# Reordering a pipelined step: vector and scalar work of the relational stage, and a router step taken out

**Profile.** One profiled execution on the slowest core, in us unless ns is written; L12 is line 12 of the kernel. 1 busy time (PEld: TensorE's weight loads), 2 busy tenths in 40 slices (PEclk: granted clock), 3 DMA queues, 4 the chain that ended last, 5 costly groups with the idle time before them and its releaser, 6 DMA issues. The chain is left out here.

```text
span 1387.9 us, 22286 instructions
## 1 busy us (share of the span) xinstructions
PE 901.5 (65%) x5441; PEld 474.4 (34%) x5442; DVE 928.7 (67%) x2432; ACT 792.0 (57%) x1337; POOL 768.3 (55%) x735
## 2 busy tenths in 40 slices
PE   2138788878885159999990355555550689999900
PEld 1125444434442124445540122222230235555400
DVE  4987799999998337777771345666654457777715
ACT  0366677767674147888880244544451568888800
POOL 3321133576875677777774011366665777777740
PEclk9558999999997569999996555555555799999955
DMA  9313301021110165543332311122111465443319
GB/s 227 121 61 108 106 32 32 15 51 36 42 47 26 38 146 115 136 93 84 82 78 84 117 32 32 45 65 70 41 33 40 88 137 118 92 88 87 73 49 314
DMA packets 218104, 113.84 MB, mean 82 GB/s; under 512 B 150236, under 2 KB 203630, under 8 KB 217232
## 3 DMA queue, kind: packets, MB, share of 16 engines
q1 hardware_dynamic: 189312, 72.20, 22.3%
q0 software_dynamic: 18176, 34.14, 7.2%
q10 hardware_dynamic: 10512, 6.29, 1.7%
HBM read 43.85 MB, written 53.18 MB: 70 GB/s over the span
## 5 line engine op out<-in xcount | busy, mean ns | idle before, releaser
L621 POOL DMA_INDIRECT slots<-ROWS,pos x256 | 268.0, 1047 | 91.4 <-issue 71.9
L1398 POOL DMA_INDIRECT results<-e1ys,e1home x156 | 168.7, 1082 | 47.6 <-issue 43.9
L1398 POOL DMA_INDIRECT results<-e2ys,e2home x156 | 168.2, 1079 | 47.5 <-issue 43.3
L1282 POOL TENSOR_TENSOR a_Z<-a_Z,a_H 128x512 f32<-128x512 f32 x48 | 72.8, 1516 | 150.8 <-ACT a_Z L1013 150.5
L1463 ACT ACTIVATE e1hf<-psum,VT 128x512 f32<-128x512 f32 x156 | 107.2, 687 | 74.1 <-PE psum L352 60.9
L1481 DVE SCALAR_TENSOR_TENSOR e1hs<-e1hf,e1hs 128x512 f16<-128x512 f32 x156 | 104.1, 689 | 61.8 <-ACT e1hs L1468 60.6
L1481 DVE SCALAR_TENSOR_TENSOR e2hs<-e2hf,e2hs 128x512 f16<-128x512 f32 x156 | 106.1, 703 | 54.1 <-ACT e2hs L1468 52.6
L1463 ACT ACTIVATE e2hf<-psum,VT 128x512 f32<-128x512 f32 x156 | 107.2, 689 | 38.0 <-PE psum L352 24.2
L1666 POOL TENSOR_TENSOR c_rs<-c_var,mhalf 128x12 f32<-128x12 f32 (+2 forms) x19 | 37.8, 1990 | 151.9 <-DVE c_var L1923 119.5
L350 PE MATMUL psum<-a_hT,WHH 128*128 128x512 f16 x144 | 59.0, 410 | 52.2 <-ACT a_Z L1013 41.6
L1468 ACT ACTIVATE e2hs<-e2hf 128x512 f16<-128x512 f32 x156 | 92.8, 621 | 0.0
(11 more groups left out here) (350 smaller groups left out, 2652.0 us busy)
## 6 DMA issues: line engine op xcount, KB each, us to landing
c_G<-results SPq DMA_DIRECT2D x32, 256.0 KB, 3.2
d_G<-results SPq DMA_DIRECT2D x32, 256.0 KB, 6.1
slots<-slots SPq DMA_DIRECT2D x16, 264.0 KB
W<-in_L_ffn_W_dram SPq DMA_DIRECT2D x16, 256.0 KB, 3.4
kept<-a_cut SPq DMA_DIRECT2D x16, 256.0 KB, 2.6
slots<-ROWS,pos POOLq DMA_INDIRECT x256, 2.3
W<-kept SPq DMA_DIRECT2D x2, 2048.0 KB, 10.1
out_dram<-X ACTq DMA_DIRECT2D x16, 256.0 KB, 5.9
```

The costliest lines, as they stand in the source:

```text
L621: pool.indirect_dma_start(out=slots, out_offset=bass.IndirectOffsetOnAxis(ap=k["pos"][:, c, t:t + 1], axis=0), in_=k["ROWS32"][:, t, :], i ...
L1282: pool.tensor_tensor(Z[p % 2][:, :], Z[p % 2][:, :], H[p][:, :], ALU.mult).then_inc(zh_sb, 1)
L1398: pool.indirect_dma_start(out=k["results"][m], out_offset=bass.IndirectOffsetOnAxis(ap=home[:, GT * b + q:GT * b + q + 1], axis=0), in_=ys ...
```

**Starting point.**

| | us |
|---|---|
| median of three runs | 1390.92 (1390.91 to 1391.9) |
| the profiled execution | 1389.81 |
| its span, first to last instruction | 1387.9 |
| granted TensorE clock over the span | 0.782 |

**Computes.**

```python
x = x + gated_graph(layernorm(x), adj)            # 3 rounds of messages and a GRU
x = x + experts(layernorm(x))                     # 8 experts, best 2 by gate score, relu
x = x + relational_graph(layernorm(x), nodemask, adj)
x = x + experts_ln(layernorm(x))                  # router softmax, best 2, gelu
```

**Change tried.** Four things, all in the relational stage. On VectorE the mixture of the new group stands ahead of the two lo parts of a step. On ScalarE the gates (`sig`) stand behind both norms and `weigh` and no longer ahead of `v_his`. The router's second choice follows the first in the same step, so rank and weigh come one step earlier, and so does place with the early table. The stage has 22 steps, not 23, and the sends start at step 7: 9 x 8 + 6 x 4 = 96, so that experts 2 issues 32 and not 36. No instruction of arithmetic is added or removed.

```diff
 def relational_sends(NG):
-    first = ROUTED + BATCH - 1 + 2
-    n = NG + ROUTED + 2
+    first = ROUTED + BATCH - 1 + 1
+    n = NG + ROUTED + 1
     return [0 if s < first else 4 * BATCH if s < NG else CARRY for s in range(n)]
...
@@ tensor, step(s)
-                b, late = batch_at(s, 1)
-                if late == 1:
+                b, late = batch_at(s, 0)
+                if late == 0:
                     rank(pe, k, Q, b, T, GB)
...
@@ scalar, step(s)
                     turned_b(s - 4)
-                if 0 <= s - 1 < NG:
-                    sig(s - 1, (s - 1) % 2)
                 if 0 <= s - 2 < NG:
                     v_his(s - 2, s % 2)
                 if s < NG:
                     norms_a(s, s % 2)
                 if 0 <= s - 3 < NG:
                     norms_c(s - 3, (s - 3) % 2)
-                b, late = batch_at(s, 1)
-                if late == 1:
+                b, late = batch_at(s, 0)
+                if late == 0:
                     weigh(act, k, Q, b, T * b, T)
+                if 0 <= s - 1 < NG:
+                    sig(s - 1, (s - 1) % 2)
                 if 0 <= s - 2 < NG:
                     general(s - 2, s % 2)
                     relu(s - 2, s % 2)
...
@@ vector, router(s)
-                b, late = batch_at(s, 2)
-                if late == 2:
+                b, late = batch_at(s, 1)
+                if late == 1:
                     place(dve, k, Q, b, T * b, T, GB)
...
                     first_choice(dve, k, Q, T * b, T)
-                b, late = batch_at(s, 1)
-                if late == 1:
                     second_choice(dve, k, Q, T)
...
@@ vector, step(s)
+                if s < NG:
+                    mixture(s, s % 2)
                 if 0 <= s - 1 < NG:
                     los_a(s - 1, (s - 1) % 2)
                 if 0 <= s - 4 < NG:
                     los_c(s - 4)
-                if s < NG:
-                    mixture(s, s % 2)
                 if 0 <= s - 3 < NG:
                     sums(s - 3, (s - 3) % 2)
```

**Predicted.** A ring of waits bounds the relational stage, then GpSimd's sends and stores; start, shorter steps, GpSimd's 13.3 us steps, restart, stores and combining sum to span 1321.8, 66.1 less than profiled, so 1325 us from the median; range 1315 to 1337.

**Outcome.** The edit saved 5.2% of the run time.

The changed kernel takes **1317.83 us** (median, 1317.66 to 1318.07) against 1390.91; the ratio is 0.9477, 95% interval 0.946 to 0.9493: 73 us or 5.2% faster. The forecast was 1325, so 66. The profiled execution's span is 1316.0 us, 71.9 less than before, and the forecast by the same count was 1321.8.

What follows compares the result with a forecast made beforehand.

Steps and rivals of the forecast that it cites:

- ring: Relational stage: waits between engines set the step at 16.79 us; the new orders shorten a plain step to 11.2.
- the likeliest rival: Whole kernel: the prediction's own account holds, 1319 to 1331 us, chance 0.72.
- rival 2: Relational stage cheaper: no send collisions (6.3 less), or TensorE denser and at 2.4 GHz (5 less); 1312 to 1319, chance 0.09.
- Start: First relational steps: VectorE's gate product of step 3 starts at 796.6, against 805.15 before.
- Plain steps: Relational steps 3, 4 and 5: 11.2 us each, between 10.6 (branch hidden) and 11.5 (branch behind the second gate).
- GpSimd takes over at step 7: Relational steps 7 to 15: GpSimd's stall of 3.77 goes, it needs 13.3 us per step; root 16 at 963.2.
- Steps 16 and 17: Relational stage: four sends each, not set by GpSimd; root 17 at 972.0, root 18 at 984.7.
- Last sends, restart, experts, combining: After root 18: last send ends 1006.8, restart 1016.2, 32 sends 42.2, 156 stores 215.5, combining 47.9; span 1321.8.
- The router's part: Relational stage: both choices in even steps make those 13.1 us, place goes into odd steps; 32 sends carried, not 36.
- rival 4: Relational stage: a missed wait makes the step 14.5, longer than GpSimd's 13.3; 22 more, 1331 to 1348, chance 0.13.
- (6): GpSimd's sends get dearer in unbroken sequence; gain gone from 2.0 us per send, 1410 at 2.2; chance 0.02.
- (3): Relational stage: two-input VectorE instructions and GpSimd exclude each other entirely; 18.1 a step, 43 more, 1368; chance 0.02.

Runs made afterwards that it cites:

- the powers: Seven unused powers of 128x8 on GpSimd behind the sends of steps 8 to 14: 1390.38 us on the kernel before, 1331.75 us on the changed kernel.
- the kernel without sends: Changed kernel with no sends up to step 15 and 16 in each of steps 16 to 21: 1388.58 us.
- the kernel with the narrow root: Changed kernel with GpSimd's root cut from 12 columns to 8, the missing factor worked out on VectorE: 1309.33 us.

**Why the prediction was right.**

The forecast was right in its range (1315 to 1337) and in its mechanism: a shorter ring up to step 6, then GpSimd's own sequence of work. The sum was 5.8 us too high by the spans, 7 by the medians, with nearly every term on the same side. The measured 1317.8 therefore lies below the band of the likeliest rival (1319 to 1331) and inside that of rival 2 (1312 to 1319), whose causes did not bring it there; that it still fell in the stated range is owed to the range having taken in half of rival 2. Point by point:

- **Start.** Root 3 was put 24.1 us behind root 0; it is 23.45 (795.29 less 771.84). Root 0 itself comes 0.9 sooner than in the profile before, ahead of anything that was changed in the steps.
- **Plain steps.** 11.2 taken, 10.51 measured, so the lower bound of 10.6 (branch hidden) was the better value. The term that was mis-sized is relu behind the gates: 1.1 us were allowed, and relu starts 0.53 behind the first gate (823.24 to 823.77). The 0.77 of the earlier trace rows was carried over to a place where it doesn't appear. It is there when relu comes behind the hi part with no gates between: 899.49 to 900.26 before, with nothing between but the branch, and 0.76 in step 17 after, which has no gates either (timeline of ScalarE):

```profile
974.18 0.63 ACT L1826 ACTIVATE ROWS<-c_norm_c 128x512 f16<-128x512 f32 x1
974.94 0.60 ACT L1801 ACTIVATE c_rl<-psum 128x512 f32<-128x512 f32 x1
```

  In the earlier trace rows two small activations of `weigh` lie in the same 0.77 and don't lengthen it. So what holds relu there runs beside ScalarE's instructions, and behind the two gates nothing is left of it. That it is the branch is likely and not shown. Three steps: 2.1 us. The step with both choices inherited the same excess, 13.1 for 12.32.
- **GpSimd takes over at step 7**: shown by the missing wait, by the powers and by the kernel without sends. 13.3 was taken and 13.16 measured. Two errors cancel in part: I added 0.3 to the issue of the next root, which follows at once (0.03 from 851.98 to 852.01), and held the collisions at what they were, while the mean send rose from 1.044 to 1.064 us. Nine steps: 1.3 us.
- **Steps 16 and 17.** 8.8 and 12.7 taken, 7.96 and 12.40 measured. In step 16 relu again comes 0.53 behind the first gate; step 17 has no gates, and its 0.3 is not taken apart.
- **Last sends, restart, experts, combining.** 22.1 + 9.4 + 42.2 + 215.5 + 47.9 = 337.1 forecast from root 18 on, 338.0 measured. That the experts stage would start with 32 sends and have no stall of its own was right: all 156 stores stayed in sequence.
- **The router's part** was forecast as four sends and an earlier start, not as a step: 4.8 us alone, and 2 to 3 on top of the orders, which is within the noise.
- **The rivals.** The ring never reached the 14.5 of rival 4: it is 10.5 and 12.3. Sends didn't become dearer in sequence (6) and no full exclusion came (3). Of rival 2 the first half is void, since collisions grew. Of its second half the sign came, and the gain did not: the granted clock was above 0.50 twice. The tables by stretches of the changed kernel (length, busy us and instructions of TensorE, its weight loads, VectorE, ScalarE and GpSimd, granted clock, DMA), the last two rows being shorter stretches:

```profile
770.00:796.00 26.00, 14.44 (x76) 6.98 (x77) 16.48 (x75) 12.50 (x25) 4.13 (x4) 0.56 0.28 82
796.00:842.00 46.00, 34.73 (x233) 19.08 (x233) 36.80 (x170) 33.09 (x68) 11.04 (x6) 0.50 0.16 48
842.00:958.00 116.00, 76.88 (x550) 42.99 (x549) 88.00 (x399) 72.55 (x152) 95.07 (x81) 0.51 0.23 71
790.00:796.00 6.00, 3.26 (x25) 2.31 (x24) 3.96 (x22) 2.17 (x4) 0.71 (x1) 0.77 0.32 91
842.00:860.00 18.00, 12.83 (x107) 7.89 (x107) 15.61 (x66) 13.08 (x31) 14.61 (x13) 0.59 0.33 98
```

TensorE was granted 0.50, the lower level of 1.2 GHz, in a stretch in which it has 34.73 of 46 us to do. It was granted 1.00, the level of 2.4 GHz, from about 793 to 796 and from about 847 to 851, and was idle for the greater part of either stretch; ahead of them it was busy for 6.57 of 7.0 us (from 785.5) and 6.68 of 7.0 us (from 840). That gave nothing to the time: the kernel with the narrow root has 0.50 in both stretches, and its root 3 follows root 0 after 23.43 us, here 23.45. In the same stretches the kernel before has 0.50 throughout. The rule of the Trainium skill that I weighed (TensorE: Matmul & The Clock Gate, "HAM oscillation"), that idle gaps between bursts let the clock drop, agrees with the two falls, which come behind waits of TensorE of 2.74 us (at 795.62) and 2.22 us (at 850.04). Why the other steps stay at 0.50, with as much work in them, no run shows.

**What to carry to other kernels.**

When a ring of waits is shortened, work out beforehand the length of the new ring (10.5 and 12.3 us here) and the busy time per round of each engine that stands in it, waits left out (13.2 for GpSimd with its sends): the largest is the new round, and gains of two edits add up only down to that floor. An order within an engine costs what stands behind its longest wait; put what is ready ahead of what is not. And where one engine works in unbroken sequence to the end of the program, count its instructions: each one removed from its sequence is worth about its full price where no wait of its own follows, and a stage finished sooner by the others is worth nothing. Where that engine still waits, as at roots 16 to 18, a removed piece only makes its wait longer.

**What the runs showed of the hardware.**

Whether a send of GpSimd collides with VectorE is decided when the send starts. Timelines of both after, the mixture and a send, and a send between two lo parts:

```profile
894.48 1.42 DVE L1547 TENSOR_TENSOR X<-X,c_G 128x512 f32<-128x512 f32 x2 [0.41 <-issue]
894.54 1.46 POOL L621 DMA_INDIRECT slots<-ROWS,pos  x1 [0.30 <-issue]
```

```profile
845.43 0.68 DVE L385 SCALAR_TENSOR_TENSOR c_tok_a<-c_norm_a,c_tok_a 128x512 f16<-128x512 f32 x1
845.66 1.29 POOL L621 DMA_INDIRECT slots<-ROWS,pos  x1 [0.31 <-issue]
...
846.20 0.69 DVE L385 SCALAR_TENSOR_TENSOR ROWS<-c_norm_c,ROWS 128x512 f16<-128x512 f32 x1
```

The send that starts 0.06 into an addition of 0.69 lasts 0.50 longer than the bare 0.96, the one 0.23 into a lo part 0.33 longer: in both the rest of VectorE's instruction less about 0.13. The second lo part begins in the midst of the same send, and neither is held. Two more things can be read from the 72 sends of the stretch. Those that start during VectorE's moments (L1877, one input) or its gate product (L1910, one input in PSUM) keep 0.95 or 0.96. And a send at 847.25, only 0.02 behind the start of a sum (L1918), keeps 0.95, while that sum takes 0.74 and not 0.69. The Trainium skill (SBUF — State Buffer, "Who interferes with whom") has whoever is first shut the other out for its whole instruction; for VectorE instructions with two SBUF inputs it says so only against a GpSimd instruction that reads SBUF, a condition that the prediction left out. By these rows it holds when VectorE is clearly first, and the send in progress at 846.20 shuts nobody out. So a collision costs at most 0.50 us, and a step had some 0.8 us of them in all (72 sends at 1.064 against 0.96).

GpSimd's power costs more with each column: 1.01 us for 4, 1.67 for 8, 2.30 for 12, for 128 partitions each.
